# Layer 0 of a four-layer fused block: the weight product on raw x first, the mixing behind it

**Profiler page.** How to read it: one execution, slowest core, us unless ns; L and a number is a source line. 1 busy time by engine, 2 the same in 40 slices (tenths; PEclk the granted TensorE clock), 3 DMA queues, 4 the chain that set the end, 5 groups by cost and what they waited for, 6 DMA issues and landing times.

```text
span 185.6 us, 2436 instructions; the slowest of 8 cores (181.2 to 185.6 us)
## 1 busy us (share of the span) xinstructions
PE 176.1 (95%) x966; PEld 148.8 (80%) x966; DVE 71.5 (39%) x150; ACT 70.5 (38%) x133; POOL 59.9 (32%) x56
## 2 busy tenths in 40 slices
PE   7999999995989999999999999999999999999990
PEld 7945999883879999988897888888888888888860
DVE  1249577981458518676515211111011111011151
ACT  3416562745133831132298207263252722201200
POOL 2000019999600081000079706428082460000000
PEclk9999999999699999999999999999999999999999
DMA  6899967054300005000003350230600000000033
GB/s 118 214 313 302 371 248 226 5 162 155 136 0 4 0 0 198 32 0 0 4 0 118 124 212 0 72 157 0 226 0 0 4 0 0 0 0 0 0 127 103
DMA packets 4107, 16.85 MB, mean 91 GB/s; under 512 B 512, under 2 KB 1280, under 8 KB 2816
## 3 DMA queue, kind: packets, MB, share of 16 engines
q1 hardware_dynamic: 4032, 16.69, 27.4%
q10 hardware_dynamic: 64, 0.00, 0.0%
HBM read 15.64 MB, written 1.05 MB: 90 GB/s over the span
## 4 chain that ended last, share of the span: by engine, by line
PE 79%; POOL 6%; DVE 5%; DMA 3%; ACT 3%; issue 1%; DVEq 0%; POOLq 0%; ACTq 0%
PE psum L442 77%; POOL piece_lo L410 3%; DMA piece_raw<-in_pieces 3%; DVE residual L1008 2%; DVE piece_lo L952 1%; POOL scratch L311 1%; PE psum L552 1%; POOL band_lo L403 1%; DVE turned_lo L958 1%; PE psum L533 1%; ACT merge_pack L822 1%; ACT piece_hi L818 1%; DVE piece_raw L948 1%; ACT turned_hi L766 0%; ACT rows L867 0%
## 5 line engine op out<-in xcount | busy, mean ns | idle before, releaser
L410 POOL TENSOR_TENSOR piece_lo<-piece_raw,piece_hi 128x512 fp32r<-128x512 f32 x36 | 48.1, 1367 | 65.4 <-ACT piece_hi L818 49.4
L1168 DVE TENSOR_TENSOR hidden_lo<-scratch,hidden_hi 128x512 fp32r<-128x512 f32 x16 | 12.7, 791 | 67.3 <-ACT hidden_hi L908 67.3
L903 ACT ACTIVATE scratch<-psum,later_pack 128x512 f32<-128x512 f32 x16 | 11.0, 688 | 46.3 <-PE psum L442 46.3
L442 PE MATMUL psum<-hidden_hi,piece_hi 128*128 128x512 f32 x64 | 25.3, 395 | 0.0
L442 PE MATMUL psum<-hidden_lo,piece_hi 128*128 128x512 f32 x64 | 25.2, 394 | 0.0
L442 PE MATMUL psum<-hidden_hi,piece_lo 128*128 128x512 f32 x64 | 25.2, 394 | 0.0
L442 PE MATMUL psum<-turned_hi,piece_hi 128*128 128x512 f32 (+1 forms) x104 | 23.2, 345 | 0.0
L818 ACT CAST piece_hi<-piece_raw 128x512 fp32r<-128x512 f32 x36 | 19.7, 618 | 8.7 <-DMA piece_raw<-in_pieces 8.7
L442 PE MATMUL psum<-turned_hi,piece_lo 128*128 128x512 f32 (+1 forms) x104 | 22.8, 341 | 0.0
L442 PE MATMUL psum<-turned_lo,piece_hi 128*128 128x512 f32 (+1 forms) x104 | 22.7, 340 | 0.0
L442 PEld LDWEIGHTS psum<-turned_hi,piece_lo 128*128 128x128 f32 x104 | 17.1, 190 | 2.4
(11 more groups left out here) (143 smaller groups left out, 245.2 us busy)
## 6 DMA issues: line engine op xcount, KB each, us to landing
piece_raw<-in_pieces SPq DMA_DIRECT2D x9, 1024.0 KB, 4.9
merge_pack<-in_merge SPq DMA_DIRECT2D x2, 512.0 KB, 8.0
rows<-in_xr SPq DMA_DIRECT2D x1, 1024.0 KB, 10.8
piece_raw<-in_pieces SPq DMA_DIRECT2D x2, 512.0 KB, 13.3
residual<-in_xT SPq DMA_DIRECT2D x2, 512.0 KB, 14.7
out<-rows SPq DMA_DIRECT2D x3, 256.0 KB, 2.7
lora_pack<-in_lora SPq DMA_DIRECT2D x1, 512.0 KB, 17.5
bands<-in_bands SPq DMA_DIRECT2D x1, 384.0 KB, 15.2
```

The lines of the kernel that those rows point to most:

```text
L410: last = nc.gpsimd.tensor_tensor(part["lo"], raw[:, n % RAW_SLOTS, q], part["hi"].bitcast(F32), ALU.subtract)
L442: return nc.tensor.matmul(dst, lhsT, rhs, start=start, stop=stop)
L903: nc.scalar.activation(hidden[:, f % 2], up_ps(f), ACT.Gelu_apprx_tanh, bias=later[:, LATER["interb"]][:, f:f + 1]).then_inc(gelu, 1)
L1168: nc.vector.tensor_tensor(hid["lo"][:, slot], hidden[:, f % 2], hid["hi"][:, slot].bitcast(F32), ALU.subtract).then_inc(hid_lo, 1)
```

**Starting point.**

| what | us |
|---|---|
| three runs, slowest core | median 187.08 (184.69 to 188.16) |
| the profiled execution, span of its slowest core | 185.6 (cores 181.2 to 185.6) |
| TensorE busy, and its share of the chain that ended last | 176.1 (95%), 79% |
| VectorE, ScalarE, GpSimd busy | 71.5, 70.5, 59.9 |
| merging ends (ten records from 12.84, 0.43 apart) | 16.8 |
| bias and mixing end, product begins | 22.6 |
| product (96 matmuls, 256 columns, 0.12 apart) ends, first turn | 34.5 |
| VectorE: the three W2 sums, between the two halves of x1 | 1.00 + 1.67 + 1.68 = 4.35 |
| second turn begins | 37.3 |
| three convolution matmuls of 512 columns from 39.83 | 0.86 |
| ScalarE: one 128x512 copy or cast | 0.58 to 0.62 |

**Reference program.**

```python
# layer 0: per-batch channel mixing, then a linear layer with low-rank updates
h = gelu(embedding @ W0 + b0); h = gelu(h @ W1 + b1)
att = softmax(h @ W2 + b2)
agg_w = einsum('bk,koi->boi', att, weight[..., 0]);  agg_b = att @ bias_k
c = einsum('boi,bih->boh', agg_w, x) + agg_b[:, :, None]
w = coeffs * scales
x = x + einsum('bsd,od->bso', c, W) + bias + einsum('ebsr,eor,e->bso', einsum('bsd,erd->ebsr', c, A), Bf, w)
# layer 1: x + top-2 gated low-rank layer (router and 4 experts) of a grouped convolution, 9 taps
# layer 2: x + linear layer with per-batch adapters, of a mixing as in layer 0
# layer 3: x + gelu(c @ inter_w + inter_b) @ output_w + output_b, c a grouped convolution
```

**Modification.** Layer 0 multiplies raw x with the merged weight first, rows as the output's partitions (`do_z0`, 512 columns of the weight moving), and mixes the product afterwards (`do_mix0`); the product of the first half is issued between the layers of the attention chain. The mixed bias is no longer spread into four banks: it is spread once, multiplied by the sums of the weight's chunks (`do_sums0`) and added on VectorE (`add_mixed_bias0`). Merging comes first, the scales in a load of their own. The split of x is made from the loaded x, its low part on GpSimd. x is no longer loaded a second time in rows (1 MB). The casts of pieces on ScalarE move behind the copies of windows and convolved rows. The tensors that matmuls read are allocated first, the packs of odd width behind them. The first half's mixing stands ahead of the last chunk of the second half's product.

```diff
+        act2 = hi_lo("turned", [P, S * ROWS])
+        hid = {part: sb(f"hidden_{part}", [P, HID_SLOTS, ROWS], F32R) for part in ("hi", "lo")}
+        piece_all = {part: [sb(f"piece_{part}{n}", [P, S * (WIDE2 if n == W2 else D)], F32R)
+                            for n in range(SPLIT_SLOTS)] for part in ("hi", "lo")}
+        band = hi_lo("band", [P, 2, SHIFTS, P])
+        low2 = hi_lo("lora_out", [P, LORA_W])
+        merge = sb("merge_pack", [P, MERGE_W])
+        rows_all = sb("rows", [P, T * WIDE2])
...
         first = sb("first_pack", [P, FIRST_W])
         mixp = sb("mix_pack", [P, MIXP_W])
...
-
-        merge = sb("merge_pack", [P, MERGE_W])
...
-            load_first("first")
             load_merge("merge0")
             load_merge("merge1")
+            load_w0(0)
+            load_x(0)
+            load_w0(1)
+            load_first("first")
             load_mix("mix_a")
-            load("xr", rows_all[:, 0:T * D])
-            for n in range(2):
-                load_w0(n)
-            for h in range(HALVES):
-                load_x(h)
+            load_x(1)
             load("bands", bands[:])
             load_first("third")
             load("later", later[:])
+            load_piece(W2)
             load_mix("mix_b")
-            load_piece(W2)
             load("lora", lora[:])
 
             sp.wait_ge(w0_lo, S)
+            sp.wait_ge(w0_summed, 1)
             load_piece(up_piece(0))
             sp.wait_ge(piece_split, W2)
             sp.wait_ge(w2_summed, 1)
...
+            def x_low(h):
+                for m in range(2):
+                    pool.wait_ge(x_hi, 2 * h + m + 1)
+                    nc.gpsimd.tensor_tensor(input_part(act2["lo"], m, h), res_half(h)[:, 2 * m:2 * m + 2],
+                                            input_part(act2["hi"], m, h).bitcast(F32), ALU.subtract)\
+                        .then_inc(x_lo, 1)
+
+            x_low(0)
+            pool.wait_ge(w0_added, 2)
+            link(nc_sum(w_sum[:], raw[:, W0, 0], raw[:, W0, 1], ALU.add))
+            pool.wait_ge(w0_added, 3)
+            link(nc_sum(w_sum[:], w_sum[:], raw[:, W0, 2], ALU.add))
+            x_low(1)
+            pool.wait_ge(w0_added, 4)
+            nc_sum(w_sum[:], w_sum[:], raw[:, W0, 3], ALU.add).then_inc(w0_summed, 1)
+            small_low(BANDS, *small_bands)
             pool.wait_ge(mix_ready, 1)
-            pool.wait_ge(w0_lo, S)
-            small_low(BANDS, *small_bands)
             pool.wait_ge(loaded["mix_b"], 16)
...
                 last.then_inc(sums_done, 1)
 
+            def do_sums0(bank):
+
+                pe.wait_ge(w0_summed, 1)
+                for s in range(S):
+                    product(psum[:, bank, s * SUM_W:(s + 1) * SUM_W], w_sum[:, tile(s)], ones[:, 0:SUM_W])
+                pe.wait_ge(loaded["third"], 16)
+                for s in range(2):
+                    last = product(psum[:, bank, S * SUM_W + s * B:S * SUM_W + (s + 1) * B],
+                                   first[:, FIRST[("cw1", "cw3")[s]]], condT)
+                last.then_inc(sums0_done, 1)
+
+            def do_z0(h, k):
+
+                for n, (i, j) in enumerate(TERMS):
+                    pe.wait_ge(w0_lo if i == "lo" else w0_hi, k + 1)
+                    pe.wait_ge(x_lo if j == "lo" else x_hi, 2 * h + k // 2 + 1)
+                    for t in range(HT * h, HT * (h + 1)):
+                        last = product(psum[:, t, :], act2[j][:, k * ROWS + t * P:k * ROWS + (t + 1) * P],
+                                       piece[i][W0][:, k, :], k == 0 and n == 0, k == S - 1 and n == 2)
+                        if k == S - 1 and n == 2:
+                            last.then_inc(z0_done, 1)
+
+            def do_mix0(h):
+
+                pe.wait_ge(y_kept, HT * (h + 1))
+                for s in range(S):
+                    for t in range(HT):
+                        last = product(bank_pair(h)[:, s, t * P:(t + 1) * P], rows[:, HT * h + t, tile(s)],
+                                       mix[0][:, HT * h + t, :], s % 2 == 0 and t == 0, s % 2 == 1 and t == HT - 1)
+                    if s % 2:
+                        last.then_inc(mixed0, 1)
+
             pe.wait_ge(filled, 1)
             keep_warm(WARM)
+            for e in range(ER):
+                merge_rank(e, range(S))
             pe.wait_ge(loaded["first"], 16)
             hidden_layer(0, lambda s: condT)
-            keep_warm(2)
+            do_z0(0, 0)
             pe.wait_ge(h_gelu, 1)
             hidden_layer(1, lambda s: h0[:, s, :])
-            keep_warm(2)
+            do_z0(0, 1)
             do_attention()
-            keep_warm(4)
-            pe.wait_ge(loaded["merge0"], 16)
-            merge_rank(0, range(3))
+            for k in range(2, S):
+                do_z0(0, k)
             pe.wait_ge(att_ready, 1)
-            product(psum[:, 3, 0:T * 2 * MK], first[0:B, FIRST["place"]],
+            pe.wait_ge(w0_added, S)
+            product(psum[:, 7, 0:T * 2 * MK], first[0:B, FIRST["place"]],
                     att_tiles[:].rearrange("p t n k -> p (t n k)")).then_inc(att_placed, 1)
...
+            for k in range(S - 1):
+                do_z0(1, k)
+            pe.wait_ge(y_kept, 1)
+            spread_bias(0, 0, True).then_inc(spread0_done, 1)
+            pe.wait_ge(y_kept, 2)
+            do_sums0(1)
+            pe.wait_ge(mix_ready, 1)
+            do_mix0(0)
+            do_z0(1, S - 1)
+            do_mix0(1)
...
-            pe.wait_ge(att_kept, 1)
-            for s in range(S):
-                spread_bias(0, s, False)
...
             do_turn(0, x1_done)
             pe.wait_ge(small_split, BANDS)
...
 
-            def x_high(s):
-                act.wait_ge(mixed0, s + 1)
-                nc.scalar.copy(act2["hi"][:, s * ROWS:(s + 1) * ROWS], psum[:, s, :]).then_inc(x_hi, 1)
-
+            def x_high(h):
+                act.wait_ge(loaded[f"x{h}"], 16)
+                for m in range(2):
+                    nc.scalar.copy(input_part(act2["hi"], m, h), res_half(h)[:, 2 * m:2 * m + 2]).then_inc(x_hi, 1)
+
+            def keep_y(t):
+                act.wait_ge(z0_done, t + 1)
+                nc.scalar.copy(rows[:, t], psum[:, t, :]).then_inc(y_kept, 1)
+
+            x_high(0)
+            for q in range(3):
+                w0_high(q)
             gelu_layer(0)
+            w0_high(3)
             gelu_layer(1)
 
-            nc.scalar.activation(scratch[:, 0:1], ones[:, 0:1], ACT.Exp)
+            nc.scalar.activation(table_load[:], ones[:, 0:1], ACT.Exp)
+            x_high(1)
             act.wait_ge(att_shifted, 1)
             nc.scalar.activation(att16[:], att16[:], ACT.Exp).then_inc(att_exp, 1)
+            for t in range(HT):
+                keep_y(t)
 
             def keep_spread2(bank):
...
-            x_high(0)
-            w0_high(1)
-            x_high(1)
-            w0_high(2)
-            x_high(2)
-            x_high(3)
-            w0_high(3)
+            act.wait_ge(loaded["bands"], 16)
+            nc.scalar.copy(small_bands[1]["hi"], small_bands[0]).then_inc(small_hi, 1)
+            for t in range(HT, T):
+                keep_y(t)
 
...
-            small_high("bands", *small_bands)
             piece_high(W2)
             small_high("later", *small_a2)
-            piece_high(up_piece(0))
             for q in range(T):
                 keep_win(0, q)
+            piece_high(up_piece(0))
+            keep_conv(0)
             small_high("lora", *small_loras)
-            piece_high(down_piece(0), range(0, 1))
-            keep_conv(0)
-            piece_high(down_piece(0), range(1, 2))
             keep_conv(1)
-            piece_high(down_piece(0), range(2, S))
 
             def exp_gates(h):
...
+            piece_high(down_piece(0), range(0, 2))
...
@@ -923,8 +949,8 @@
...
-                part = slice(s * ROWS, (s + 1) * ROWS)
-                nc.vector.tensor_tensor(act2["lo"][:, part], psum[:, s, :], act2["hi"][:, part].bitcast(F32),
-                                        ALU.subtract).then_inc(x_lo, 1)
-
+            for e in range(ER):
+                scale_rank(e)
+            add_low_rank(0)
+            add_low_rank(1)
+            weight_low(0)
+            add_low_rank(2)
+            weight_low(1)
+            add_low_rank(3)
+            weight_low(2)
             dve.wait_ge(att_done, 1)
             link(nc.vector.tensor_tensor(
                 att16[:], psum[0:B, 2, 0:2 * MK].rearrange("p (n k) -> p n k", n=2),
...
             link(nc.vector.tensor_reduce(att_sum[:], att16[:], AXX, ALU.add))
             link(nc.vector.reciprocal(att_sum[:], att_sum[:]))
...
-                .then_inc(att_kept, 1)
             dve.wait_ge(loaded["mix_a"], 16)
             link(nc.vector.tensor_scalar(chosen[:], count[:], mixp[0:R2, MIXP["adapter"]], None, ALU.is_equal))
+            dve.wait_ge(att_placed, 1)
+            nc.vector.tensor_copy(att[:], psum[:, 7, 0:T * 2 * MK].rearrange("p (t n k) -> p t n k", t=T, n=2))\
+                .then_inc(att_kept, 1)
```

(93 more changed lines are left out.)

19 lines of the change are left out of this document (5 added, 14 removed).

**Estimate beforehand.** TensorE was taken to set the end. Summed by when it comes free: 1.0 us lost, 1.5 gained on the wait, 2.0 on the clock, 0.8 on tiles, 3.3 off 187.1, giving 183.8 us, range 179.5 to 187.8.

**Effect.** New time over old: 1.0624, so slower.

The changed kernel took 197.47 us (median of 5 runs, 196.79 to 198.43), the kernel before 187.08 us (median of 5 runs, 184.69 to 188.78). The ratio is 1.0624, with a 95% interval of 1.0551 to 1.0697: slower by 6%.

A forecast was written before the change was run, and what follows sets the result against it.

The forecast's parts named there:

- the first turn at 33.4 us: Layer 0: TensorE takes up the first half of layer 0's result at about 33.4 us instead of 34.6.
- 0.3 and 1.4 us saved on matmuls: Layer 0's product: 96 matmuls become 48 of 512 columns, saving 0.3 us; six of eight bias matmuls go, saving 1.4.
- 1.5 for the sums: Layer 0: the change pays with sums, an estimated 1.5 us.
- the new wait: Layer 0: a new wait of about 1.3 us while ScalarE copies the product's last two tiles, 0.6 us each.
- the attention chain and the mixing matrix: Layer 0: TensorE waited behind these; they now run under the first half's product; no separate size given.
- VectorE's W2 sums ahead of the second half of x1: Layer 0: VectorE reaches these 4.35 us sums at about 32.3 us; x1(1) ends near 38, second turn 1.0 us later.
- the copy of the convolved rows: Layer 1: no longer behind a cast, so TensorE's 2.0 us without work at 43.9 us shrinks; 1.5 us gained.
- 2.0 us back from the clock: Layer 1: the granted clock fell to 0.66 right after TensorE's wait at 43.9 us; that 2 us loss may go too.
- aligned tiles: Down and up matmuls: should alignment explain 0.234 against 0.228 us steps, 1 us is possible; 0.8 was counted.
- The predicted way to the other side: TensorE runs dry for the later first pack and x1(1), the clock falls there too: 191 us; slower by over 2%: 0.13.

**Why the prediction was wrong.**

The prediction was 183.8 us, range 179.5 to 187.8, with 0.13 on slower by over 2%; the kernel took 197.5 us.

**Main cause: the new front.** It is the largest single part of the loss, 5.3 of 11.5 us, to within about 0.6; moving the W2 sums away and nine warming matmuls gave 3.1 us more, and for 3.1 us the cause stays open. The kernel before hides the attention chain's small layers under the loads of the merge packs: TensorE was busy 3.97 of the 4.1 us ahead of the merging. The changed kernel merges first, but merging began at 9.6 us (median of the cores) instead of 9.4: the merge packs landed 1.9 and 1.5 us sooner, and VectorE's scaling stood behind the load of the batch numbers, which landed at 6.3 to 8.8 us instead of 3.6 to 4.2. TensorE was idle for 5.3 us in the slowest core; the granted clock was then 0.50 (1.2 GHz instead of 2.4), 16 merge records took 9.5 us where full clock needs 7.1, and the chain's matmuls came on top of the product. With the old front put back and the scaling freed of the batch numbers, raw x still multiplied first, merging ended at 16.4 to 16.9 us, the first turn came at 35.0 to 36.0 us instead of 38.5 to 41.3, and the mean span of the cores above 0.9 of the clock fell from 193.1 to 187.8 us. The kernel before with nothing but the new order of the tensors had 181.6 us there, which makes the 11.5. Two terms of the front can be priced by themselves: of two cores that began to merge at the same moment, the one whose clock had fallen reached the first turn 1.7 us later, and the chain's place inside the product cost 1.6 us from the product's start to the first turn (20.6 us and more instead of 19.0).

**Step that failed: the first turn at 33.4 us.** The first turn is where TensorE takes up the first half of layer 0's result. The terms that the prediction names add up to a loss: 0.3 and 1.4 us saved on matmuls, 1.5 for the sums and 1.3 for the new wait paid, which is 1.1 us later than the 34.6 before. Its 33.4 us needs another 2.3 us of gain, and the only thing named for it is the attention chain and the mixing matrix, "which TensorE waited behind". TensorE did not wait behind them: in the slowest core of the kernel before it was busy 24.97 of the 25.00 us from the start of the merging to the first turn, and in no core was there an idle time of over 0.1 us between the two. So that term was worth nothing, and taking the chain out of the time of the loads had a price that the prediction left out: it took the end of the merging of before, 16.8 us, and went on from there. The first turn came 5.8 us later than before, not 1.2 us sooner. The named terms themselves were near: with the front put back it came at 35.0 to 36.0 us, 0.7 to 1.6 us behind the median of 34.3 before, and the wait for the last copies was 0.93 us where 1.3 was expected.

**Half right: VectorE's W2 sums ahead of the second half of x1.** The prediction saw the mechanism and had the two turns 4.9 us apart, 33.4 and 38.3; because it had the first turn early, the second came out only 1.0 us later than before. It came 8.1 us later. Measured, the sums took 1.46 + 1.65 + 1.66 = 4.8 us and TensorE waited 2.56 us for x1 behind them; the turns were 5.6 us apart, and with the sums alone moved away 2.8 to 2.9. That brought the router's first gated turn 3.0 us nearer to the first turn and was worth 1.9 us of time (195.6 us): behind it TensorE waited longer for the gates, since the moved sums stood ahead of them, and then ran longer at the lower clock.

**Right, and not seen at the end: the copy of the convolved rows.** The idle time ahead of the router's matmuls shrank from 2.1 to 0.35 us in the slowest core, and from a median of 1.5 to 0.35 us over the cores. Other waits took its place: from the second turn to the first gated turn the cores needed 15.5 us instead of 14.5.

**Failed: 2.0 us back from the clock.** The prediction tied the fall of the clock to that one wait. Other waits took its place. In the slowest core the clock was 0.50 for 3.4 us behind the wait for x1, and from 63.4 to 73.6 us behind the wait for the router's gates, where TensorE was idle for 2.2 us; the cores' mean clock was 0.926 to 0.970 instead of 0.987 to 1.000. From the delta to layer 3, 36.5 us at full clock, they needed 39.0 us on average and up to 41.1. With four warming matmuls in that wait the clock still fell in six of eight cores; with nine, the old front and the sums moved away, it held in three of four. The share of this term alone was not measured.

**Not in the prediction: GpSimd beside VectorE's small operations.** The low half of x, the sums of W0 and a mixing matrix for layer 2 that is now built later put GpSimd beside VectorE's attention and router chains. Router operations of 0.17 to 0.19 us took 0.87 and 1.08 us while GpSimd worked, in the front's chain one of 0.21 us took 1.25 us. The reduction with one input, between them, kept its 0.15 us. The Trainium skill, SBUF — State Buffer, section Terms, says that VectorE and GpSimd arbitrate for a shared pair of ports, held exclusively for a whole instruction. By that rule, the trace agrees: each of the two slow operations of the router has two inputs in SBUF and lasts to within 0.05 us of the end of a GpSimd instruction of 1.04 us. Moving GpSimd's work was not tried. With front, sums and warming undone, 3.1 us of the loss were left, and there four router operations still took 4.31 us in one core instead of 0.72. That GpSimd is the cause of this rest is likely by these numbers, not shown; the product on raw x itself is the other candidate.

**Right, and more than expected: aligned tiles.** The prediction had up to 1 us, counted as 0.8; alone they gave 1.5 us in layer 3 (86.16 instead of 87.65 us) and a ratio of 0.9931. That it is the alignment, and not another effect of the addresses, was not tried.

The predicted way to the other side, TensorE running dry for the first pack and for x1 with the clock falling in the gaps, at 191 us, was the kind of thing that happened, but for merging first, and with more lost (197.5 us); it got 0.13 of the chances. That the first half's mixing stands ahead of the second half's last chunk was not tried alone; in the trace TensorE waits 0.93 us for the last two copies in spite of it.

**What to carry to other kernels.**

Before work is moved out of the time in which the first loads are on their way, write down what will fill that time, when each load really lands, and what stands ahead of its first user in that engine's program: moving two loads to the front brought them in 1.5 to 1.9 us sooner here, and the work behind them not at all. Count as a gain only a wait that the trace shows: TensorE was busy throughout the stretch in which a wait was taken to be removed. Where a serial engine does optional work between two things that the bounding engine waits for, move it, but look for the next wait that it will stand in. A wait removed gives its clock loss back only if no other wait takes its place.

**What the runs showed of the hardware that was not expected.**

Addresses alone changed the pace of matmuls: with the tensors that they read allocated first, and packs of 957, 677 and 492 words a partition behind them, 512-column matmuls on the hidden tiles stepped 0.226 us instead of 0.234 with no other change, and layer 3 took 86.16 instead of 87.65 us. The Trainium skill, SBUF — State Buffer, section Specifications (TRN2), gives cachelines of 16 bytes and a penalty for each crossing to a new line. By that rule, the trace agrees in sign: 957 words are 3828 bytes, no multiple of 16, so what lies behind such a pack starts inside a line if the tensors follow each other without a gap, which no trace shows (492 words are a multiple of 16 bytes). Which tensor matters was not tried.

A tiny load on another queue, 3.8 KB of batch numbers, took 2.9 to 3.5 us to land in the kernel before, where it was that queue's first; in the changed kernel, with a second tiny load (2.0 KB of scales) ahead of it and the two merge packs beside it, it took 5.1 to 7.7 us, and the scales 4.4 to 7.4. With the first pack again ahead of the merge packs on the main queue, the scales took 3.2 to 4.9 us, but the batch numbers behind them still 5.7 to 7.8.

Router operations of VectorE on 8 to 32 elements took five to six times as long beside GpSimd's instructions of 1.04 us: 0.87 to 1.08 us instead of 0.17 to 0.19.
